# Second attention: one angle for sine and cosine, two heads on the 128 rows

### What does this kernel compute?

```python
def _phi(x, rf, m):                       # x: heads of Q or of K, rf: 64 x 16
    norms_sq = jnp.sum(x * x, axis=-1, keepdims=True)
    proj = jnp.einsum('bhtd,md->bhtm', x, rf)
    scale = jnp.exp(-norms_sq * 0.5) / math.sqrt(m)
    return jnp.concatenate([jnp.cos(proj), jnp.sin(proj)], axis=-1) * scale
Qf, Kf = _phi(Q, rf, m), _phi(K, rf, m)
KV = jnp.einsum('bhnd,bhnv->bhdv', Kf, V)
QKV = jnp.einsum('bhnd,bhdv->bhnv', Qf, KV)
K_sum = jnp.sum(Kf, axis=2)
Z = jnp.maximum(jnp.einsum('bhnd,bhd->bhn', Qf, K_sum)[..., None], 1e-06)
out = (QKV / Z).transpose(0, 2, 1, 3).reshape(B, T, D)
return out @ wo.T
```

### What does the change do?

A head's 64 angles are made once. Two heads share the 128 rows (`rf` holds the directions for an even head in columns 0 to 63 and for an odd head in 64 to 127). The sine is taken of the rounded angle; the cosine is taken as the sine of a quarter turn less the absolute value of the angle, which VectorE makes by clearing the sign bit. A group now has one bank of angles, one rounding pass, one subtraction, one absolute value and two sine passes. The kernel product sums a sine and a cosine part over 64 rows each, with odd and even heads in two banks. The sines of a group come one step later in the list. TensorE multiplies constants four times before the first kernel product and twice before the second. The quarter-turn product, its memsets and the permutation of the heads are gone.

```diff
 # order1()
             for n in range(4 * NT):
-                yield "angles", 2 * n
-                yield "angles", 2 * n + 1
+                yield "angles", n
                 if n == 4 * NT - 1:
                     yield "onT", NT - 2
-                yield "sin", 2 * n
-                yield "sin", 2 * n + 1
+                if n:
+                    yield "sin", n - 1
...
             end, last = 4 * NT - 1, NT - 1
+            yield "sin", end
...
+        IDLE_BANK, IDLE = 5, (4, 2)
 # attn1_pe(pe)
             pe.wait_ge(rfs_ready, 1)
-            pe.wait_ge(filled, 4)
             pe.wait_ge(v_ready, NT)
             for step, n in order1():
                 if step == "angles":
                     if n % 2:
                         continue
-                    t, j = n // 8, n % 8
-                    if n >= 4:
-                        pe.wait_ge(F_taken, n - 2)
-                    halves = [(F_BANK[(n + b) % 4], slice(b * HALF, (b + 1) * HALF)) for b in range(2)]
-                    for bank, r in halves:
-                        nc.tensor.matmul(ps[:, bank, :], quarter[r, :], ones_row[r, :], start=True, stop=False)
+                    t, c = n // 4, n % 4 // 2
+                    if n >= 2:
+                        pe.wait_ge(F_taken, 2 * (n - 2) + 1)
                     for a in range(2):
-                        for bank, r in halves:
-                            mm = nc.tensor.matmul(ps[:, bank, a * 2 * P:(a + 1) * 2 * P], rfs[r, SLOT[2 * (j % 4) + a] % HT, :],
-                                                  qkT1[r, t, j // 4, :, :], start=False, stop=(a == 1))
+                        for b in range(2):
+                            r = slice(b * HALF, (b + 1) * HALF)
+                            mm = nc.tensor.matmul(ps[:, F_BANK[(n + b) % 3], a * 2 * P:(a + 1) * 2 * P], rfs[r, a, :],
+                                                  qkT1[r, t, c, :, :], start=True, stop=True)
                             if a == 1:
                                 mm.then_inc(F_full, 1)
                 elif step == "kernel":
-                    g = n % 4
                     if n == 0:
                         pe.wait_ge(qks_ready, 1)
-                    pe.wait_ge(feat_ready, 2 * n + 2)
+                    for _ in range(IDLE[n] if n < len(IDLE) else 0):
+                        nc.tensor.matmul(ps[:, IDLE_BANK, 0:2 * D], ident, const[:, 0:2 * D], start=True, stop=True)
+                    pe.wait_ge(feat_ready, n + 1)
                     if n:
                         pe.wait_ge(A_taken, n)
-                    for a in range(4):
-                        for b in BLOCKS:
-                            mm = nc.tensor.matmul(ps[b, A_BANK, a * BLOCK:(a + 1) * BLOCK], feat[:, 4 * g + a, 1, b],
-                                                  feat[:, 4 * g + a, 0, b], start=True, stop=True)
+                    for a in range(2):
+                        for f in range(2):
+                            for b in BLOCKS:
+                                for j in range(2):
+                                    r = slice(j * HALF, (j + 1) * HALF)
+                                    mm = nc.tensor.matmul(ps[b, A_BANK + j, a * BLOCK:(a + 1) * BLOCK],
+                                                          feat[r, n % 4, f, a, 1, b], feat[r, n % 4, f, a, 0, b],
+                                                          start=(f == 0), stop=(f == 1), tile_position=(r.start, b.start))
                     mm.then_inc(A_full, 1)
 # attn1_act(act)
-                    act.wait_ge(F_taken, n + 1)
-                    if n >= 8:
-                        act.wait_ge(A_full, n // 2 - 3)
-                    j = n % 8
-                    nc.scalar.activation(feat[:, 2 * j:2 * j + 2, :, :].rearrange("p a b n -> p (a b n)"),
-                                         vt[:, n % 3, :], ACT.Sin, scale=-SIN_SCALE).then_inc(feat_ready, 1)
+                    act.wait_ge(F_taken, 2 * n + 1)
+                    if n >= 4:
+                        act.wait_ge(A_full, n - 3)
+                    sine, cosine = (feat[:, n % 4, f].rearrange("p a j n -> p (a j n)") for f in range(2))
+                    nc.scalar.activation(sine, vt[:, n % 3, :], ACT.Sin, scale=-SIN_SCALE)
+                    act.wait_ge(F_taken, 2 * n + 2)
+                    nc.scalar.activation(cosine, va[:, n % 2, :], ACT.Sin, scale=-TWO_PI,
+                                         bias=const[:, C_TURN:C_TURN + 1]).then_inc(feat_ready, 1)
 # attn1_dve(dve, st)
+                    dve.wait_ge(F_taken, 2 * n + 1)
+                    if n >= 2:
+                        dve.wait_ge(feat_ready, n - 1)
+                    nc.vector.tensor_scalar(va[:, n % 2, :].bitcast(I32), vt[:, n % 3, :].bitcast(I32), 0x7FFFFFFF, None,
+                                            ALU.bitwise_and).then_inc(F_taken, 1)
```

More of the change, by code:

```diff
@@ L51 @@
 HT = HC // 2
-SLOT = [HT * (i // 2 % 2) + 2 * (i // 4) + i % 2 for i in range(HC)]
-HEAD_IN = [SLOT.index(i) for i in range(HC)]
 E = 8
@@ L81 @@
 C_ROW0, C_IOTA, C_HEAD, C_ROUND = (4 * P + BLOCK + n * E for n in range(4))
-C_SLOT = C_ROUND + 1
+C_TURN = C_ROUND + 1
+C_SLOT = C_TURN + 1
 C_ALL = C_SLOT + CAP
@@ L104, in constants @@
     c[:, C_IOTA:C_IOTA + E] = np.arange(E)
-    c[:, C_HEAD:C_HEAD + HC] = np.repeat(HEAD_IN, DH1)[:, None] == np.arange(HC)[None, :]
+    c[:, C_HEAD:C_HEAD + HC] = np.repeat(np.arange(HC), DH1)[:, None] == np.arange(HC)[None, :]
     c[:, C_ROUND] = ROUND
+    c[:, C_TURN] = np.pi / 2
     c[:, C_SLOT:] = np.arange(CAP)
@@ L129, in build @@
         qkv_odd = area_x[:, 0:QKV0]
-        feat = area_x[:, 0:H1 * 2 * P].rearrange("p (h j n) -> p h j n", h=H1, j=2)
+        feat = area_x[:, 0:4 * 2 * 4 * P].rearrange("p (u f a j n) -> p u f a j n", u=4, f=2, a=2, j=2)
         area_w = sb("area_w", [P, 3 * KD * F0 + KF * D])
@@ L139, in build @@
         w1 = sb("w1", [P, 4, KD, D])
-        rfb = sb("rfb", [P, HT, P])
-        rfs = sb("rfs", [P, HT, P])
+        rfb = sb("rfb", [P, 2, P])
+        rfs = sb("rfs", [P, 2, P])
         wslot = sb("wslot", [P, 2, W0])
@@ L159, in build @@
         outer_rstd = sb("outer_rstd", [P, NT])
-        area_a = sb("area_a", [P, QKV0 + 4 * 4 * P])
+        area_a = sb("area_a", [P, max(QKV0 + 4 * 4 * P, 2 * 4 * P + NT * D + 5 * 4 * P)])
         qkv = (area_a[:, 0:QKV0], qkv_odd)
@@ L172, in build @@
         vt = area_a[:, o + NT * D:o + NT * D + 3 * 4 * P].rearrange("p (b n) -> p b n", b=3)
-        quarter = sb("quarter", [P, P], BF16)
-        ones_row = sb("ones_row", [P, 4 * P], BF16)
+        o += NT * D + 3 * 4 * P
+        va = area_a[:, o:o + 2 * 4 * P].rearrange("p (b n) -> p b n", b=2)
         rc = sb("rc", [P, 2, 4])
@@ L224, in build @@
         o += NT * H1 * (DH1 + 1)
-        am = area_q[:, o:o + 2 * 4 * BLOCK].rearrange("p (b a n) -> p b a n", b=2, a=4)
+        am = area_q[:, o:o + 2 * 4 * BLOCK].rearrange("p (b j a n) -> p b j a n", b=2, j=2, a=2)
         qks = sb("qks", [P, NT, 2, H1])
@@ L1362, in values1_dve @@
             ins.then_inc(vs_ready, 1)
-        F_BANK = (1, 2, 6, 4)
+        F_BANK = (1, 2, 6)
         A_BANK = 3
@@ L1468, in attn1_pe @@
                         for b in BLOCKS:
-                            mm = nc.tensor.matmul(ps[b, 5, hd * (DH1 + 1):(hd + 1) * (DH1 + 1)], am[b, n % 2, a, :],
+                            mm = nc.tensor.matmul(ps[b, 5, hd * (DH1 + 1):(hd + 1) * (DH1 + 1)], am[b, n % 2, a % 2, a // 2, :],
                                                   vs1[b, t, hd, :], start=True, stop=True,
@@ L1505, in attn1_act @@
                         act.wait_ge(feat_ready, n - 2)
-                    nc.scalar.activation(vt[:, n % 3, :], ps[:, F_BANK[n % 4], :], ACT.Identity,
+                    nc.scalar.activation(vt[:, n % 3, :], ps[:, F_BANK[n % 3], :], ACT.Identity,
                                          bias=const[:, C_ROUND:C_ROUND + 1]).then_inc(whole_ready, 1)
                 elif step == "sin":
-                    act.wait_ge(F_taken, n + 1)
-                    if n >= 8:
-                        act.wait_ge(A_full, n // 2 - 3)
-                    j = n % 8
-                    nc.scalar.activation(feat[:, 2 * j:2 * j + 2, :, :].rearrange("p a b n -> p (a b n)"),
-                                         vt[:, n % 3, :], ACT.Sin, scale=-SIN_SCALE).then_inc(feat_ready, 1)
+                    act.wait_ge(F_taken, 2 * n + 1)
[6 more added lines that the diff above has]
+                                         bias=const[:, C_TURN:C_TURN + 1]).then_inc(feat_ready, 1)
                 elif step == "onT":
@@ L1521, in attn1_dve @@
         def attn1_dve(dve, st):
-            image = const[:, C_IMAGE:C_IMAGE + BLOCK].unsqueeze(1).to_broadcast([P, 4, BLOCK])
+            image = const[:, C_IMAGE:C_IMAGE + BLOCK].unsqueeze(1).unsqueeze(1).to_broadcast([P, 2, 2, BLOCK])
             for step, n in order1():
@@ L1528, in attn1_dve @@
                     dve.wait_ge(whole_ready, n + 1)
```

(24 more changed lines are left out.)

### What did one profiled run look like?

The page is one execution under the profiler, slowest core; times in us unless marked ns, Lnnn a source line. Parts: engine busy times, 40 slices in busy tenths (PEclk is TensorE's granted clock), DMA queues, the critical chain, the costliest instruction groups (busy, mean ns, idle before and its releaser), DMA issues.

```text
span 363.9 us, 10275 instructions
## 1 busy us (share of the span) xinstructions
PE 324.1 (89%) x4224; PEld 276.3 (76%) x4238; DVE 199.1 (55%) x634; ACT 172.3 (47%) x436; POOL 194.1 (53%) x134
## 2 busy tenths in 40 slices
PE   4999999999986999999998899678888599999984
PEld 3888898788965999999986488455666498987762
DVE  1743224455237456566666630657878657566565
ACT  1145424445142444444445033898883245676550
POOL 0010784443452969999965469000144599991053
PEclk9999999999999899999999579999899779999998
DMA  7999991000072199988792292000010139842123
GB/s 284 431 380 431 424 426 72 32 0 2 29 270 93 64 342 345 364 304 291 255 403 84 59 345 119 2 4 2 4 33 32 45 86 319 280 170 59 38 77 117
DMA packets 15888, 64.71 MB, mean 178 GB/s; under 512 B 2912, under 2 KB 8032, under 8 KB 11104
## 3 DMA queue, kind: packets, MB, share of 16 engines
q1 hardware_dynamic: 14304, 59.83, 43.2%
q0 software_dynamic: 1536, 4.20, 3.6%
HBM read 54.65 MB, written 9.37 MB: 176 GB/s over the span
## 4 chain that ended last, share of the span: by engine, by line
PE 66%; DVE 18%; ACT 8%; issue 3%; DMA 3%; POOL 1%; SPq 0%; ACTq 0%; DVEq 0%
PE ps L923 9%; PE ps L553 8%; PE ps L925 8%; PE ps L924 8%; PE ps L560 4%; PE ps L611 4%; PE ps L588 4%; PE ps L1667 3%; DVE area_a L1529 3%; DVE hid L1024 3%; PE ps L1308 3%; DVE hid L1019 3%; PE ps L572 2%; ACT area_a L1506 2%; ACT ps L990 1%
## 5 line engine op out<-in xcount | busy, mean ns | idle before, releaser
L1178 POOL TENSOR_TENSOR wslot<-wslot 128x1024 bf16<-128x1024 f32 x48 | 89.2, 1895 | 22.4 <-DMA wslot<-blob_dram 18.6
L923 PE MATMUL ps<-xeT,wslot 128*128 128x0 bf16 (+1 forms) x224 | 42.5, 231 | 3.8 <-DVE xeT L1013 3.6
L924 PE MATMUL ps<-xeT,wslot 128*128 128x0 bf16 (+1 forms) x224 | 42.5, 232 | 0.0
L925 PE MATMUL ps<-xeT,wslot 128*128 128x0 bf16 (+1 forms) x224 | 42.5, 232 | 0.0
L1178 POOL TENSOR_TENSOR area_w<-area_w 128x1024 bf16<-128x1024 f32 x20 | 37.2, 1892 | 0.0
L1047 DVE TENSOR_TENSOR ps<-act_g,ps 128x160 f32<-128x160 f32 x64 | 21.0, 328 | 27.0 <-ACT act_g L980 25.0
L1529 DVE SCALAR_TENSOR_TENSOR area_a<-area_a,ps 128x512 f32<-128x512 f32 x32 | 20.5, 683 | 27.0 <-ACT area_a L1506 26.9
L553 PE MATMUL ps<-area_y,area_w 128*128 128x128 f32 x256 | 32.1, 280 | 1.9 <-ACT area_a L639 0.7
L553 PEld LDWEIGHTS ps<-area_y,area_w 128*128 128x128 f32 x256 | 29.7, 192 | 3.6 <-ACT area_a L639 1.4
L708 POOL DMA_INDIRECT area_y<-slots_dram,slot x16 | 15.4, 965 | 30.2 <-DMA slots_dram<-ye 26.0
L923 PE MATMUL ps<-hid,wslot 128*128 128x0 bf16 (+1 forms) x160 | 28.7, 222 | 2.6 <-DVE hid L1019 2.4
(11 more groups left out here) (213 smaller groups left out, 917.0 us busy)
## 6 DMA issues: line engine op xcount, KB each, us to landing
wslot<-blob_dram SPq DMA_DIRECT2D x16, 1024.0 KB, 7.3
wslot<-blob_dram SPq DMA_DIRECT2D x4, 2048.0 KB, 13.3
area_w<-blob_dram SPq DMA_DIRECT2D x6, 1024.0 KB, 9.0
slots_dram<-hid SPq DMA_DIRECT2D x8, 544.0 KB, 12.1
area_q<-blob_dram SPq DMA_DIRECT2D x2, 2048.0 KB, 19.3
area_w<-blob_dram SPq DMA_DIRECT2D x2, 2048.0 KB, 7.8
area_q<-blob_dram SPq DMA_DIRECT2D x2, 1024.0 KB, 19.9
xe<-slots_dram SPq DMA_DIRECT2D x14, 128.0 KB, 2.1
```

Of the source, the lines that this page charges most:

```text
L923: nc.tensor.matmul(out, high, x_high, start=first, stop=False)
L924: nc.tensor.matmul(out, high, x_low, start=False, stop=False)
L925: return nc.tensor.matmul(out, low, x_high, start=False, stop=last)
L1178: return nc.gpsimd.tensor_tensor(w_low[L][s][:, at], w_at[L][s][:, at], w_high[L][s][:, at], ALU.subtract)
```

### How long did it take before?

| | |
|---|---|
| profiled execution, its own time | 365.54 us |
| its span | 363.9 us |
| mean granted TensorE clock | 0.954 |
| TensorE busy | 324.1 us (89%) |
| VectorE busy | 199.1 us (55%) |
| ScalarE busy | 172.3 us (47%) |
| GpSimd busy | 194.1 us (53%) |
| feature stage, by the trace | from about 229 us to about 273 us |

### What happened to the run time?

The edit cost 2.9% of the run time.

The changed kernel takes 377.74 us (median of 4 runs, 374.93 to 379.68); the kernel before took 368.4 us (4 runs) beside it. The ratio is 1.029 (95% interval 1.024 to 1.035): slower by 9 us, outside the predicted range of 362.5 to 375. The ratios here leave out executions more than 1.5% above a kernel's fastest, which matters for one experiment, whose executions spread with TensorE's granted clock.

The account below looks back on a forecast made before the run. The prediction took ScalarE to set the pace in the second attention's feature stage; the stage ending 1 to 3 us later, partly returned by VectorE's lighter load, gave net +1.2 us: 369.0 us, range 362.5 to 375.

Parts of the forecast that it names:

- ScalarE loses a pass per group, VectorE trades a subtraction for an absolute value: Second attention's feature stage: ScalarE loses 10.9 us; VectorE loses 16 x 0.683 us, gains 16 absolute values of 0.4 to 0.68.
- The new order joins ScalarE and TensorE: Feature stage, every second step: ScalarE stands still for the kernel product and most of the angles, with handovers about 1.75 us.
- A pair of groups costs 2 x 1.9 + 1.75 = 5.55 us: Feature stage: a pair takes 5.55 us, against 5.1 undisturbed before and about 5.5 with the routing's disturbances.
- The stage was forecast to end 1 to 3 us later: Feature stage's end: 1 to 3 us later through the gaps, part of it returned at the end by VectorE's lighter load.
- The strongest way to slower: less clock, 375 us: Feature stage: TensorE, idle a third of it, is granted less clock, stretching each gap: 375 us; slower by over 1%: 0.32.
- The multiplied constants are nearly free: Before the first kernel products: six products, 1.06 us each, end about when VectorE has scaled the values, nearly free.
- The kernel product's instructions double: Kernel product in ScalarE's gap every second step: twice as many instructions, 0.39 becomes about 0.85 us.

### Why was the prediction wrong?

The main cause of the measured 2.9%: in the changed stage ScalarE and TensorE take turns, TensorE stands idle between its bursts, and its granted clock falls to 0.50 (1.2 GHz) from about 240 to past 270 us, where the kernel before had 1.00 up to 260 us and 0.83 from there to 270. With the same waits, and a product of constants put into every second step of TensorE's list, the mean clock over the whole kernel, 0.90 to 0.92 in the changed kernel, was 0.954 to 0.972 in the faster half of the executions (the kernel before: 0.944 to 0.967), and these were slower than before by 1.0% (interval 0.5 to 1.5%) and not by 2.9% (2.4 to 3.5%); the median of all the executions was slower by 1.6%. So some half to two thirds of the loss is the clock. The rest is the waits and the work at full clock, which no run tells apart.

- *ScalarE loses a pass per group, VectorE trades a subtraction for an absolute value.* Right. ScalarE's busy time fell by 9.8 us over the kernel, and the absolute value cost 0.43 us, within the estimate of 0.4 to 0.68. None of it reached the end: ScalarE's rounding waited 15.0 us for angles, before 1.8 us.
- *The new order joins ScalarE and TensorE.* Right, and strong: one such wait added to the kernel before, at every second kernel product and with no other change, made it slower by 6.4%, more than the whole change did, and much of it with the clock at 1.00; that shows what such a wait can do, and not its part of the 2.9%. But making the angles one step earlier (2.4% slower than before) or the kernel product one step later (2.7%) did not win the time back. In the first the wait moved to ScalarE's copies of the transposes (20.5 us, in the changed kernel 11.6); in the second TensorE itself was late, with 6.1 us of pauses inside its kernel products. Both still had clocks of 0.65 to 0.85 in most of the stage.
- *A pair of groups costs 2 x 1.9 + 1.75 = 5.55 us.* This term was too small twice. First, it put one kernel product and the angles into ScalarE's gap; the transposes were named beside it and not added. The chain shows far more there: two kernel products, the sums, the output projection or the logits, a transpose and the angles, so that a pair took 5.9 to 6.6 us with the clock at full (in the run with the product of constants in every second step). Second, all its durations were taken at the full clock. At half, the projection took 2.00 us and not 1.06, the angles 2.06 and not 1.11, and the same kind of pair 8.80 us and not 6.55. The stage was forecast to end 1 to 3 us later; it ended 9.6 us later.
- *The strongest way to slower: less clock, 375 us.* The mechanism was named, but held to be the less likely case, left out of the sum and sized too low. The forecast of 369.0 us is about what the kernel gives when the clock is mostly held (367.72 to 371.98 us in the executions that the 1.0% rests on); that is partly luck, since the pair in its sum was too short at full clock as well. With half the clock for most of the stage it gives 377.7. The Trainium skill ("TensorE: Matmul & The Clock Gate", section "HAM oscillation — how this bites in real kernels") describes a loop that waits between bursts of products and starts every burst at the lower clock. The trace agrees in that: 0.50 in each window from 240 to 270 us, with TensorE busy 7.1 to 8.7 of 10 us; but the waits described there are for transfers, and here TensorE waits for ScalarE.
- *The multiplied constants are nearly free.* They cost nothing that shows, and are no cause of the loss: without them the clock was down by 234 us and not from 239 us, and the kernel was 3.6% slower than before; the intervals of the two overlap (2.8 to 4.5% and 2.4 to 3.5%).
- *The kernel product's instructions double.* They do, at somewhat less than the price forecast (0.76 us at full clock, forecast 0.85). They are not the main cause: with only the sine half of that sum computed, the clock still fell to 0.50 and the kernel was still 2.2% slower.

What stays open: how much of the lost clock is owed to the waits and how much to the TensorE work that the change took out of the stage (the quarter-turn product and half of the angles). Putting that work back as such was not tried; the wait added to the kernel before, with all of that work in place, took the clock down too, but only for parts of the stage. Nor is it known why TensorE pauses inside the kernel products.

### What carries over to other kernels?

Work taken from the busiest engine of this stage did not pay, because another engine got a wait within the same step in exchange. Read the lists of both engines in order and put everything that stands between the wait and the next handover into the gap, not only the two products that changed. Where TensorE is left with bursts and waits, price its part at both clock levels, and ask which the stage will be granted; here that was worth about as much as all the rest of the loss, or up to twice as much. A filling product belongs where the chain shows TensorE idle: one per two steps brought the loss to 1.0 to 1.6%; one per step held the clock better and left the loss at 2.1%, for in every pair one stood on the chain with 0.84 us.

### What was not expected of the hardware?

TensorE stopped for 0.8 to 1.9 us in the middle of a kernel product of 64 short instructions, with no engine to wait for in the profile: once for 1.34 us in the changed kernel, at 237.8 us, right before its clock fell, and 6.1 us in all where the kernel product was made one step later. In the kernel before, no kernel product was cut in two by such a pause between 228 and 285 us. The pauses do not explain the clock by themselves: with only the sine half of the kernel product there was none, and the clock fell to 0.50 all the same; with a product of constants in every second step there was one of 1.19 us at 239.05 us, and the clock stayed at 1.00 to 250 us. Nor does the length of one wait tell: the kernel before stood idle for 2.27 us ahead of its first kernel product (229.4 to 231.65 us) and kept 1.00. Nor does TensorE's busy time in the profile: in 228 to 240 us it was 7.27 us in the kernel before, which kept 1.00, and 10.08 us in the changed kernel, whose clock fell at the end of that stretch.
